# Thirty-two gathers of the first expert layer: four in flight, a pair's fourth pick summed apart, residual copied into PSUM

## The edit

A gather waits for the landing of the one four before it. The fourth pick's landing is counted on a semaphore of its own per tile. The residual of each pair is copied into its PSUM bank by ScalarE, behind four small matmuls of zeros that open the banks, and the identity matmuls go. TensorE adds the first three picks of both tiles of a pair, then the fourth of both.

```diff
+        def gathered(t, k):
+            if k < TOP0 - 1:
+                return back_ld[t], 16 * (k + 1)
+            return scattered[t % TOP0], 16 * (NT + t // TOP0 + 1)
...
             def gather(t, k):
-                if len(asked) >= 2:
-                    before, pick = asked[-2]
-                    pool.wait_ge(back_ld[before], 16 * (pick + 1))
+                if len(asked) >= 4:
+                    pool.wait_ge(*gathered(*asked[-4]))
...
-                    in_offset=...(ap=packed[:, n:n + 1], axis=0)).then_inc(back_ld[t], 16)
+                    in_offset=...(ap=packed[:, n:n + 1], axis=0)).then_inc(gathered(t, k)[0], 16)
...
+                for p in range(NT // 2):                                   # ScalarE, behind its last evacuation
+                    if p % 2 == 0:
+                        act.wait_ge(tiles_done, N + p // 2 + 1)
+                    act.activation(bank(4 + p), flat(XB[:, 2 * p:2 * p + 2, :]), ACT.Copy).then_inc(y_seeded, 1)
...
             def sum_pair(p):
                 pe.wait_ge(diag_ready, 2 * TOP0 * (p + 1))
-                for t in (2 * p, 2 * p + 1):
-                    pe.matmul(pair_bank(t), ident[:], XB[:, t, :], start=(t % 2 == 0), stop=False, ...)
-                    pe.wait_ge(back_ld[t], 16 * TOP0)
-                    for k in range(TOP0):
-                        ins = pe.matmul(pair_bank(t), DIAG[t, k], BACK[t][:, k, :], start=False, ...)
+                pe.wait_ge(y_seeded, p + 1)
+                for picks in (range(TOP0 - 1), range(TOP0 - 1, TOP0)):
+                    for t in (2 * p, 2 * p + 1):
+                        pe.wait_ge(*gathered(t, picks[-1]))
+                        for k in picks:
+                            ins = pe.matmul(pair_bank(t), DIAG[t, k], BACK[t][:, k, :], start=False, ...)
                 ins.then_inc(pair_sum, 1)
...
+                for p in range(NT // 2):                                   # TensorE, behind the last expert tile
+                    if p == 2:
+                        pe.wait_ge(y_evac, N)
+                    ins = pe.matmul(bank(4 + p), zb[:, 0:P], zb[:], start=True, stop=True, ...)
+                    if p % 2:
+                        ins.then_inc(tiles_done, 1)
...
-                    if p == 1:
-                        pe.wait_ge(y_evac, SLOT_TILES)
                     sum_pair(p + 1)
```

More of the change, by code:

```diff
@@ L773, in gather @@
                     out=BACK[t][:, k, :], out_offset=None, in_=yg,
-                    in_offset=bass.IndirectOffsetOnAxis(ap=packed[:, n:n + 1], axis=0)).then_inc(back_ld[t], 16)
+                    in_offset=bass.IndirectOffsetOnAxis(ap=packed[:, n:n + 1], axis=0)).then_inc(gathered(t, k)[0], 16)
             for k in range(2):
@@ L2076, in sum_pair @@
                 pe.wait_ge(diag_ready, 2 * TOP0 * (p + 1))
-                for t in (2 * p, 2 * p + 1):
-                    pe.matmul(pair_bank(t), ident[:], XB[:, t, :], start=(t % 2 == 0), stop=False, skip_group_check=True)
-                    pe.wait_ge(back_ld[t], 16 * TOP0)
-                    for k in range(TOP0):
-                        ins = pe.matmul(pair_bank(t), DIAG[t, k], BACK[t][:, k, :], start=False, stop=(k == TOP0 - 1),
-                                        skip_group_check=True)
+                pe.wait_ge(y_seeded, p + 1)
[3 more added lines that the diff above has]
+                        for k in picks:
+                            ins = pe.matmul(pair_bank(t), DIAG[t, k], BACK[t][:, k, :], start=False, stop=(k == TOP0 - 1),
+                                            skip_group_check=True)
                 ins.then_inc(pair_sum, 1)
@@ L2175, in down @@
                     if i < 2 * CHUNKS and c == 0:
-                        pe.wait_ge(y_seeded, (hf + 1) * NT // 4)
+                        pe.wait_ge(y_seeded, NT // 2 + (hf + 1) * NT // 4)
                     _, _, _, _, dh, dl = quad_slot(q)
@@ L2257, in sparse_pe @@
                         down(i - 2)
+                for p in range(NT // 2):
+                    if p == 2:
+                        pe.wait_ge(y_evac, N)
+                    ins = pe.matmul(bank(4 + p), zb[:, 0:P], zb[:], start=True, stop=True, skip_group_check=True)
+                    if p % 2:
+                        ins.then_inc(tiles_done, 1)
             pe.wait_ge(ld_x, 16)
```

## What the kernel has to compute

```python
top_w, top_idx = jax.lax.top_k(scores, TOP_K)            # TOP_K = 4 of 16 experts
top_w = top_w / jnp.sum(top_w, axis=-1, keepdims=True)
...
out = jnp.einsum('bske,keh->bskh', act, down_proj)       # every expert's row of 256
sel = jnp.take_along_axis(out, top_idx[..., None], axis=2)
return jnp.sum(sel * top_w[..., None], axis=2)           # _L0_ffn_ref
...
x = _layernorm(x + _L0_ffn_ref(x, ...))                  # 4 x 256 tokens of 256
x = _layernorm(x + _L1_attn_ref(x, ...))                 # needs the x above
```

## Where the time went without the edit

| quantity | value |
|---|---|
| median of 3 runs | 616.25 us (610.33 to 621.52) |
| profiled execution, its own time | 609.72 us |
| its span | 607.9 us |
| mean granted TensorE clock | 0.945 |
| PE busy | 532.0 us (88%) |
| POOL busy | 348.3 us (57%) |
| gathers (L772), POOL busy | 28 into FA of 956 ns, 4 into OGATE of 952 ns |
| DMA FA<-yg,tix in the chain of waits | 8% of the span |

### Profiler output for the unedited kernel

One profiled execution on the slowest core, in us unless ns is written; L12 is line 12 of the kernel. 1 busy time (PEld: TensorE's weight loads), 2 busy tenths in 40 slices (PEclk: granted clock), 3 DMA queues, 4 the chain that ended last, 5 costly groups with the idle time before them and its releaser, 6 DMA issues.

```text
span 607.9 us, 9589 instructions
## 1 busy us (share of the span) xinstructions
PE 532.0 (88%) x3069; PEld 434.0 (71%) x3069; DVE 325.2 (53%) x721; ACT 225.3 (37%) x531; POOL 348.3 (57%) x316
## 2 busy tenths in 40 slices
PE   7998986169998999497989768799999999999995
PEld 4666676159887889386646347688888888888884
DVE  4636686825765444133599978552323343343275
ACT  3545542325555775313521111453222222222233
POOL 3484022777998965661079754037637676599180
PEclk9979997669999999888999899799999999999999
DMA  8999892245776865430000034001532343244022
GB/s 255 372 386 381 287 348 83 104 156 152 241 226 199 244 204 160 128 87 26 1 1 1 0 109 125 1 1 62 155 105 79 105 139 105 69 121 127 22 69 70
DMA packets 72865, 83.71 MB, mean 138 GB/s; under 512 B 7617, under 2 KB 63698, under 8 KB 72818
## 3 DMA queue, kind: packets, MB, share of 16 engines
q1 hardware_dynamic: 33490, 38.90, 21.1%
q10 hardware_dynamic: 35968, 35.26, 17.5%
q0 software_dynamic: 3360, 8.93, 4.6%
HBM read 48.61 MB, written 34.47 MB: 137 GB/s over the span
## 4 chain that ended last, share of the span: by engine, by line
PE 57%; DMA 11%; DVE 10%; POOL 6%; issue 4%; ACT 2%; POOLq 0%; ACTq 0%; DVEq 0%
PE PS L1857 45%; DMA FA<-yg,tix 8%; POOL xg L696 3%; DMA FA<-xg 3%; DVE FA L1815 2%; DVE PS L1797 2%; PE PS L2317 1%; PE PS L1954 1%; PE PS L1932 1%; PE PS L2206 1%; POOL EW L740 1%; PE PS L2329 1%; PE PS L2230 1%; DVE HC L1318 1%; PE PS L2116 1%
## 5 line engine op out<-in xcount | busy, mean ns | idle before, releaser
L1857 PE MATMUL PS<-XH,EW 128*128 128x512 f32 x400 | 134.1, 401 | 0.3 <-DVE EW L1218 0.3
L1857 PEld LDWEIGHTS PS<-XH,EW 128*128 128x128 f32 x400 | 76.8, 192 | 16.8 <-DVE EW L1218 0.7
L1587 DVE TENSOR_TENSOR FA<-OGATE,PS 128x512 f32<-128x512 f32 x42 | 28.9, 688 | 108.5 <-ACT OGATE L1020 93.8
L1857 PE MATMUL PS<-XL,EW 128*128 128x512 f32 x200 | 79.7, 399 | 0.0
L1857 PE MATMUL PS<-EW,XH 128*128 (+2 forms) x252 | 76.5, 386 | 2.9 <-issue 1.5
L1020 ACT ACTIVATE OGATE<-PS 128x512 f32<-128x512 f32 x48 | 28.7, 598 | 125.9 <-PE PS L1857 125.9
L1857 PE MATMUL PS<-EW 128*128 128x256 f32 x288 | 62.9, 284 | 0.6 <-DVE W1L L1592 0.4
L813 POOL TENSOR_TENSOR FA<-FA,QT 128x1024 f32<-128x1024 f32 (+1 forms) x16 | 37.4, 2339 | 37.7 <-DVE FA L1815 37.7
L1857 PE MATMUL PS<-EW,W1L 128*128 128x256 f32 x192 | 54.3, 283 | 0.0
L1857 PEld LDWEIGHTS PS<-EW 128*128 128x128 f32 x288 | 49.3, 190 | 4.3 <-DVE W1L L1592 1.5
L1857 PEld LDWEIGHTS PS<-EW,XH 128*128 128x128 f32 x252 | 44.4, 196 | 8.0 <-issue 2.5
(11 more groups left out here) (384 smaller groups left out, 1207.3 us busy)
## 6 DMA issues: line engine op xcount, KB each, us to landing
xg<-EQ ACTq DMA_DIRECT2D x1, 16384.0 KB, 60.7
EG<-in_gateup SPq DMA_DIRECT2D x16, 448.0 KB, 4.1
yg<-EQ ACTq DMA_DIRECT2D x1, 6016.0 KB, 19.9
FA<-xg ACTq DMA_DIRECT2D x47, 128.0 KB, 2.5
yg<-FA ACTq DMA_DIRECT2D x47, 128.0 KB, 2.6
ED<-in_down SPq DMA_DIRECT2D x16, 224.0 KB, 4.6
EG<-in_gateup SPq DMA_DIRECT2D x16, 192.0 KB, 3.1
FA<-in_gateup SPq DMA_DIRECT2D x16, 192.0 KB, 3.2
```

Of the source, the lines that this page charges most:

```text
L1587: dve.tensor_tensor(mixed[:, i % MIXED, :], sil_t[:, i % 2, :], bank(step_bank(i) + 1), ALU.mult).then_inc(mixed_dve, 1)
L1857: ins = pe.matmul(o, l, r, start=start and i == 0, stop=stop and i == n - 1, skip_group_check=True)
```

## A guess before measuring

The chain of gathers was taken to bound the kernel; TensorE's sums, from about 251.3 us with 15.1 and about 1.3 us of work, end near 267.7 instead of 281.2 us, 13.5 us less: 602.7 us, range 597 to 609.

## On the chip

Change in run time: -2.0%.

The changed kernel takes 601.55 us (median of 10 runs, 597.99 to 606.01) where the kernel before takes 616.08 us (10 runs). The ratio is 0.9796, with a 95% interval of 0.9755 to 0.9837: 12.6 us less, between 10.0 and 15.1 us. The two medians lie 14.5 us apart; the ratio is that of the means of the runs in the fast state, which leaves out one run of the kernel before (621.52 us). The prediction was 602.7 us, with a range of 597 to 609.

What follows compares the result with a forecast made beforehand.

Steps and rivals of the forecast that it cites:

- the sum: Gathers: 220.29 us plus 31 issues of 1.28 us plus two pauses of about 1.3 us, last landing near 265.4 us.
- the chain of gathers: From 220.29 us to the sums' end at 281.17 us, DMA upon DMA bounds the kernel, all on the path to the end.
- The forecast gain: End of the sums moves from 281.2 to 267.7 us, 13.5 us less, and the second layer moves up by it.
- GpSimd's issue becomes the limit: In the gathers, issues every 1.28 us set the pace, with the last issue near 262.6 us.
- four in flight would cover the slow landings of the first level too: Four issues, 4 x 1.28 = 5.1 us, cover a landing of 2.81 us and about the first, slow one of 4.95 us.
- TensorE would be the later one: At the end of the sums, TensorE finishes near 267.7 us, after the last gather's landing near 265.4 us.
- TensorE's own term: In the sums, 64 instructions cost 15.1 us, at 1.89 us for eight, and three transposes of pairs about 1.3 us.
- The start of the sums: Expert tiles end at about 250.3 us; after zeros and a first copy of about 0.6 us, sums start at about 251.3 us.
- the sums would run at full clock: First sums, at half speed after the long idle (3.78 us for eight), should not be so after a short idle.
- the DMA queue itself bounds the gathers: Rival: four in flight land no faster than two; only the tail shrinks, some 2.5 us, to about 613.5 us; chance within 2% 0.36.
- the line of 2%: For the whole time, a gain of 12.3 us; chances 0.60 faster by over 2%, 0.36 within 2%, 0.04 slower.

## Review

### Why the prediction came out: the pace of the gathers, and a first level that cost more than the sum had

The main cause is the number of gathers in flight. From the first issue of a gather to the last it is 55.2 us before and 43.4 us in the changed kernel; with four in flight alone put into the kernel before it is 43.5 us, and the kernel took 607.34 us, 3.1 to 11.5 us less. The second, smaller part is the sums: from the last issue to the end of the last sum it is 5.7 us before and 3.5 us in the changed kernel, and 3.5 us too with the new sums (residual copied, fourth pick apart) and only two in flight. Alone these leave no measurable difference in the time (613.07 us, from 3.4 us less to 0.6 us more). So of the 14.0 us that the traces show from the first gather to the end of the last sum (the stretch), some 11.8 us are the gathers' and 2.2 us the sums'. These are single executions. Timed, four in flight alone gave some 7.3 us, at most 11.5 us, and the new sums alone 1.4 us, so the gathers' share may be smaller than the traces have it, but it is the one part that is clear of noise by itself. Behind the sums the kernel runs as before (327.0 us against 326.7 us).

Point by point:

- That the chain of gathers bounds this part, and that all of it lies on the path to the end: the runs agree. The forecast gain was 13.5 us; the stretch gained 14.0 us, and the times 12.6 us (10.0 to 15.1). That 13.5 us and 14.0 us are so close is in part luck, since two terms of the sum were off in opposite directions: the gathers' was 1.0 us too small, TensorE's some 1.5 us too large, as the points below show.
- That GpSimd's issue becomes the limit, at the 1.28 us of the scatters: in the changed kernel gathers follow each other every 1.26 us from the second level on, without waiting for a landing. With three in flight instead of four the last level also ran at 1.29 us, since 3 x 1.26 = 3.8 us still covers the 2.7 to 2.8 us of an undisturbed landing.
- That four in flight would cover the slow landings of the first level too (5.1 us against one of 4.95 us before): this step failed. The trace before already had a landing of 5.59 us, that of the third gather, longer than four issues. In the changed kernel the third gather landed after 6.61 us, three gathers waited, and the eight took 10.7 us from first to last issue where the forecast's sum had 7 x 1.28 = 9.0 us. While tiles are still loaded and stored, more in flight bought speed in steps: 15.7 us with two, 12.8 us with three, 10.7 us with four.
- That TensorE would be the later one, done at 47.4 us behind the first gather: the time was nearly right (46.9 us), but not which chain ended last. The late first level pushed the last landing to 46.1 us behind the first gather (269.33 + 2.72 - 225.92) instead of 45.1 us, and TensorE's last instructions waited 0.40 us for it. TensorE's own term was too large by some 1.5 us: sixteen instructions of sums follow one another after 3.5 us and not 2 x 1.89 us, as in the rows the end of one group runs over the start of the next (the first starts at 256.83 us and the second at 260.36 us), and two transposes of pairs and not three lie before the last sum. The start of the sums was nearly right, 30.9 us behind the first gather against a forecast of 31.0 us, again by two errors: the 250.3 us read as the end of the expert tiles includes two residual instructions of the first sum (249.69 to 250.28 us), and zeros, copy and start took 1.5 us (255.31 to 256.83 us) instead of 1.0 us.
- That the sums would run at full clock once the long idle is gone: the granted clock over the sums was 1.00, where it was 0.56 in the first seven us of them before; sixteen instructions took 3.69 us instead of eight in 3.78 us. With four in flight alone an idle of 1.88 us stood before the sums, and their first eight took 1.97 us; with two in flight and the new sums an idle of 4.28 us came back, and sixteen took 6.53 us. The Trainium skill, TensorE: Matmul & The Clock Gate, section "Part 1: The HAM clock gate", has the array's clock at 1.2 GHz after idling and 2.4 GHz when kept busy; this case's trace agrees, with 0.56 and 1.00 of 2.4 GHz.
- That at the worst the DMA queue itself bounds the gathers, four in flight land no faster than two, and only the tail shrinks, by 2.5 us: four in flight were faster at every level, so this did not come. The tail alone, with two in flight and the new sums, shrank by 2.2 us.

The forecast set the gain close to the line of 2%, and there it came: the ratio is 0.9796, and its interval holds 0.98.

### What to carry to other kernels

For a run of indirect DMAs, divide the time to landing by the pace of issue, and keep at least that many in flight. Here that is 2.75 / 1.26 = 2.2: two in flight ran at 1.54 us each in the last level, three at 1.29 us, four at 1.26 us, and from there the issuing engine set the pace. Where landings were slower, in the first level, even four were not always enough: one to three gathers of that level waited in each trace, and more than four were not tried. Before shortening the consumer of such a chain, see whether it waits at each step; here its own rearrangement took 2.2 us off behind the last gather and left no measurable gain in the kernel's time as long as only two gathers were in flight. When several DMAs are in flight, give those that overlap on one target semaphores of their own, as the change does for the fourth pick: the Trainium skill, DMA: Bandwidth & Descriptors, section "Why a DMA increments its semaphore by 16 and not by 1", says that two in flight on one semaphore can fill each other's count; no run here shows it.

### What the runs showed of the hardware that was not expected

A gather of 128 rows of 1 KB mostly lands 2.7 to 2.8 us after its issue begins in the last level, where the DMA engines were 0.40 busy in the changed kernel (256.5 to 269.5 us); single ones there took 3.4 to 4.0 us in four of the seven traces. In the first level, beside the loads and stores of the expert tiles and with the DMA engines 0.87 busy (225.92 to 236.64 us), the longest landings took 6.61 us (changed kernel), 6.67 us (four in flight alone) and 7.42 us (three in flight); with two in flight, before, the first and third had taken 4.95 and 5.59 us. The queue was faster as a whole with more in flight there (10.7 us for the eight with four, 12.8 us with three, 15.7 us with two), though its slow gathers took longer. The Trainium skill, DMA: Bandwidth & Descriptors, section "SWDGE vs HWDGE vs iDMA", has each DMA engine take turns between the queues that GpSimd's and the other engines' DMAs feed; the slow landings beside tile traffic agree with that, but no run here takes the tile traffic away or parts this from other kinds of contention. By the same page's section "Anatomy of one DMA — SWDGE (gpsimd) path", a DMA takes about 2.0 us and its bytes at 436 GB/s, an estimate of 2.3 us for 128 KB; the 2.7 us measured is longer, and the measurement decides.

Also, a single late landing can cost twice: in one execution of the changed kernel with a tile's four picks summed together, a gather landed 1.1 us later than usual, TensorE idled 2.05 us, and the granted clock of 0.66 behind it made the last sixteen instructions 1.8 us longer.
